# A graph network layer: one gather in 62 through SyncE, 16-bit column indices, columns in two fixed buffers, a square root later on ScalarE

**Profiler page.** One profiled execution on the slowest core, in us unless ns is written; L12 is line 12 of the kernel. 1 busy time (PEld: TensorE's weight loads), 2 busy tenths in 40 slices (PEclk: granted clock), 3 DMA queues, 4 the chain that ended last, 5 costly groups with the idle time before them and its releaser, 6 DMA issues.

```text
span 2040.4 us, 40976 instructions
## 1 busy us (share of the span) xinstructions
PE 1481.9 (73%) x7574; PEld 844.8 (41%) x7574; DVE 1574.1 (77%) x9178; ACT 974.5 (48%) x3641; POOL 1470.1 (72%) x1558
## 2 busy tenths in 40 slices
PE   1588887777767766667667667777777777788887
PEld 1245554344434433334334334444444444344444
DVE  7577776787788787788878878878878778887755
ACT  5245553445455455445454545545544545544433
POOL 7777777777777777777777777777777777777502
PEclk6699998989899999999999999889898898989988
DMA  6622225222222222222222222222222222222101
GB/s 191 125 58 59 58 58 55 56 54 53 54 53 53 58 51 55 54 53 53 54 53 53 53 54 58 53 54 53 53 53 52 53 59 48 58 53 63 41 21 43
DMA packets 171954, 118.82 MB, mean 58 GB/s; under 512 B 34531, under 2 KB 145500, under 8 KB 171708
## 3 DMA queue, kind: packets, MB, share of 16 engines
q0 software_dynamic: 48896, 50.12, 13.8%
q1 hardware_dynamic: 122668, 65.87, 12.1%
q10 hardware_dynamic: 144, 0.63, 0.1%
HBM read 106.68 MB, written 6.40 MB: 55 GB/s over the span
## 4 chain that ended last, share of the span: by engine, by line
DVE 43%; issue 18%; POOL 12%; DVEq 12%; PE 11%; ACT 2%; DMA 1%; POOLq 0%; ACTq 0%
DVE xcol L746 13%; POOL hrow L440 12%; DVE onehot L776 8%; DVE bn L721 7%; DVE cen L734 4%; DVE node_in L705 4%; DVEq L743 4%; DVEq L744 3%; DVEq L696 2%; PE l L946 2%; DVEq L776 1%; PE agg L981 1%; DVE st L730 1%; PE l L964 1%; DVE st L727 1%
## 5 line engine op out<-in xcount | busy, mean ns | idle before, releaser
L440 POOL DMA_INDIRECT hrow<-h_tab,src_tab x1488 | 1410.6, 948 | 453.3 <-issue 450.9
L746 DVE COPY xcol<-node_in x2304 | 343.3, 149 | 203.8 <-issue 172.8
L946 PE MATMUL l<-h,w 128*128 128x512 f32 x392 | 237.1, 689 | 293.5 <-ACT h L548 293.4
L776 DVE TENSOR_SCALAR onehot<-iota,dst_tab,rstd 128x64 f32<-128x64 f32 x1564 | 378.7, 337 | 1.4 <-issue 1.3
L531 ACT ACTIVATE h<-l,w 128x512 f32<-128x512 f32 x196 | 134.5, 686 | 442.6 <-PE l L973 388.8
L981 PE MATMUL agg<-onehot,cen 128*64 128x64 f32 x3128 | 224.5, 225 | 118.4 <-DVE onehot L776 118.1
L981 PEld LDWEIGHTS agg<-onehot,cen 128*64 128x64 f32 x3128 | 197.3, 138 | 158.4 <-DVE onehot L776 144.0
L946 PEld LDWEIGHTS l<-h,w 128*128 128x128 f32 x392 | 60.2, 193 | 455.3 <-ACT h L548 452.8
L512 ACT ACTIVATE xcol<-node_in x2304 | 237.9, 185 | 6.2
L964 PE MATMUL l<-xT,w 128*128 128x512 f32 x392 | 237.3, 692 | 0.0
L995 PE MATMUL l<-h,w 128*128 128x512 f32 x392 | 220.9, 646 | 0.1
(11 more groups left out here) (162 smaller groups left out, 1703.1 us busy)
## 6 DMA issues: line engine op xcount, KB each, us to landing
arow<-in_edge_attr_dram SPq DMA_DIRECT2D x195, 256.0 KB
hrow<-h_tab,src_tab POOLq DMA_INDIRECT x1488
node_in<-zeros SPq DMA_DIRECT2D x1, 3328.0 KB, 25.0
xn<-in_x_dram SPq DMA_DIRECT2D x3, 1024.0 KB, 10.3
h_tab<-hn SPq DMA_DIRECT2D x3, 1024.0 KB
out_dram<-hn SPq DMA_DIRECT2D x12, 256.0 KB, 2.1
nat<-in_src_dram SPq DMA_DIRECT2D x1, 768.0 KB
nat<-in_dst_dram SPq DMA_DIRECT2D x1, 768.0 KB
```

The lines of the kernel that those rows point to most:

```text
L440: pool.indirect_dma_start(out=hrow[0:n, g % SLOTS, j, :], out_offset=None, in_=table, in_offset=bass.IndirectOffsetOnAxis(ap=indices(j)[0: ...
L746: last = nc.vector.tensor_copy(xcol[0:H, bass.ds(m, 1), p:p + 1].rearrange("d o p -> d (o p)"), node_in[H:P, bass.ds(col_rows[p - p0], 1)])
L776: last = nc.vector.tensor_scalar(onehot[:, j, q, :], iota[:, :], dst_tab[:, bass.ds(i * CPG - CPG + q // 2, 1), q % 2:q % 2 + 1], rstd[:, ...
L946: pe.matmul(ps_l2[:, 0:m], wl2[:, :], h1[:, 0:m], start=True, stop=True).then_inc(s_l2, 1)
```

**Old kernel.**

- time, median of 3 runs: 2043.13 us (2040.28 to 2043.64)
- profiled execution, its own time / its span: 2042.25 us / 2040.4 us
- VectorE (DVE) busy: 1574.1 us (77%)
- TensorE (PE) busy: 1481.9 us (73%)
- GpSimd (POOL) busy: 1470.1 us (72%)
- ScalarE (ACT) busy: 974.5 us (48%)
- gathers, line 440: 1410.6 us busy, 948 ns each
- VectorE's column copies, line 746: 2304, 149 ns each; 203.8 us idle before them
- granted TensorE clock, mean: 0.926

**Computes.**

```python
h = relu(layernorm(x))
msg = concat([h[src], edge_attr])                 # 200,000 x 128
msg = mlp1(msg)      # 3 layers of 64 with relu, layer norm, output layer
agg = segment_sum(msg, dst, num_segments=12500)
out = x + h + mlp2(concat([h, agg, u[0]]))
```

**Patch.** SyncE fetches one tile per turn: the last tile of the sixth group of the turn (OWN), 128 rows of 256 bytes, one DMA per row, 16 rows beside each group's attribute load, with the row number read into a register. GpSimd's 62 gathers of a turn become 61. The indices of the columns are read as 16-bit words. xcol has two fixed buffers instead of 18 that are chosen by a register, and VectorE waits before the first column of a turn until the buffer has been read. The columns are split 24, 24, 16, 16, 16, 16, 16 instead of 20, 20, 20, 20, 16, 16, 16 over the first seven groups. ScalarE's square root stands behind the eviction of the second layer in each group instead of ahead of the copy of the attributes.

```diff
--- before.py
+++ after.py
@@ -60,9 +60,11 @@
     LOOPS = (GROUPS - 3 - I1) // LOOP
     TURNS = 2 * LOOPS
     I2 = I1 + LOOPS * LOOP
+    OWN = I1 + 5
+    EACH = P // SLOTS
     COLG = I1 + SLOTS - 1
-    COLUMNS = [(0, 20), (20, 40), (40, 60), (60, 80), (80, 96), (96, 112), (112, 128)]
-    COLS_MOST = 20
+    COLUMNS = [(0, 24), (24, 48), (48, 64), (64, 80), (80, 96), (96, 112), (112, 128)]
+    COLS_MOST = 24
     PAD = -float(1 << 22)
     SLOW = 64
     assert E % SLOW == 0
@@ -84,6 +86,8 @@
 
     HANDED = {}
     for m in range(TURNS):
+        HANDED[OWN + m * SLOTS] = (TILES - 1,)
+    for m in range(TURNS):
         HANDED[COLG + m * SLOTS] = (TILES - 2, TILES - 1)
 
     def taken(g):
@@ -112,11 +116,12 @@
         hn = sb("hn", [P, NBE * HALF, H])
         assert TURNS * P <= NBE * HALF * H
 
-        def source_row(r):
-
-            return hn[r:r + 1, :, :].rearrange("o a d -> o (a d)")[:, 0:TURNS * P].bitcast(i32).rearrange("o (m p) -> o m p", p=P)
-
-        col_src = [source_row(0), source_row(64)]
+        def source_row(r, width=P):
+
+            return hn[r:r + 1, :, :].rearrange("o a d -> o (a d)")[:, 0:TURNS * width].bitcast(i32).rearrange("o (m p) -> o m p", p=width)
+
+        own_src = source_row(32)
+        col_src = [source_row(r, P // 2).rearrange('o m p -> o (m p)').bitcast(mybir.dt.uint16).rearrange('o (m p) -> o m p', p=P) for r in (0, 64)]
         nat = sb("nat", [P, 2, CBLK, CHUNK], i32)
         natf = sb("natf", [P, CBLK, CHUNK])
         base_f = sb("base_f", [P, CBLK])
@@ -126,7 +131,8 @@
         hrow = sb("hrow", [P, SLOTS, TILES, H])
         arow = sb("arow", [P, 2, TILES, H])
         idx = sb("idx", [P, 2, TILES], i32)
-        xcol = sb("xcol", [P, TURNS, P])
+        own = sb("own", [P, 2, 2, H])
+        xcol = sb("xcol", [P, 2, P])
         xT = sb("xT", [P, GROUP])
         h0 = sb("h0", [P, NODES])
         h1 = sb("h1", [P, NODES])
@@ -192,6 +198,7 @@
         s_bad = sem("s_bad")
         s_tstat = sem("s_tstat")
         s_hn, s_hnv = sem("s_hn"), sem("s_hnv")
+        s_own, s_ownix = [sem("s_own0"), sem("s_own1")], sem("s_ownix")
         s_colix, s_cold = sem("s_colix"), sem("s_cold")
         s_tabst = sem("s_tabst")
         s_var, s_root = sem("s_var"), sem("s_root")
@@ -256,6 +263,12 @@
 
             e0 = g * GROUP + (CPG - 1) * CHUNK
             return src[e0:e0 + TURNS * SLOTS * GROUP].rearrange("(o m e) -> o m e", o=1, e=SLOTS * GROUP)[:, :, t:CHUNK:2]
+
+        def tile_halves(g, t):
+
+            e0 = g * GROUP + (CPG - 1) * CHUNK
+            return src[e0:e0 + TURNS * SLOTS * GROUP].bitcast(mybir.dt.uint16).rearrange(
+                "(o m e) -> o m e", o=1, e=2 * SLOTS * GROUP)[:, :, 2 * t:2 * CHUNK:4]
 
         block = ctx.enter_context(nc.Block())
 
@@ -369,11 +382,25 @@
             sp.wait_ge(s_xs, 2 * NBE)
             sp.wait_ge(s_hTc, NBE)
             with nc.allow_non_contiguous_dma("every other value"):
+                sp.dma_start(own_src, tile_sources(OWN, 1)).then_inc(s_ownix, 16)
                 for t in range(2):
-                    sp.dma_start(col_src[t], tile_sources(COLG, t)).then_inc(s_colix, 16)
-            with sp.Fori(33, GROUPS - 2, 2) as g:
-                load_attr(g, 1)
-                load_attr(g + 1, 0)
+                    sp.dma_start(col_src[t], tile_halves(COLG, t)).then_inc(s_colix, 16)
+            sp.wait_ge(s_ownix, 16)
+            own_regs = [sp.alloc_register(f"own_row{c}") for c in range(EACH)]
+            with sp.Fori(0, LOOPS) as n:
+                for k in range(2):
+                    first = OWN + k * SLOTS
+                    for q in range(SLOTS):
+                        load_attr(n * LOOP + (first - 7 + q), (first - 7 + q) % 2)
+                        if q == 0:
+                            sp.wait_ge(s_tra, n * LOOP + (first - LOOP + 1))
+                        sp.reg_load(own_regs, own_src[0:1, bass.ds(n * 2 + k, 1), q * EACH:(q + 1) * EACH])
+                        own_rows = [sp.snap(r, min_val=0, max_val=N - 1) for r in own_regs]
+                        for e in range(EACH):
+                            p = q * EACH + e
+                            sp.dma_start(own[p:p + 1, k, 1, :], h_tab[bass.ds(own_rows[e], 1), :]).then_inc(s_own[k], 16)
+            for g in range(OWN - 7 + TURNS * SLOTS, GROUPS - 1):
+                load_attr(g, g % 2)
             g = GROUPS - 1
             sp.wait_ge(s_trb, g - 1)
             for c in range(TAILC):
@@ -437,8 +464,10 @@
 
             def gather(g, table, indices):
                 for j, n in taken(g):
+                    beside_own = j == TILES - 2 and HANDED.get(g) == (TILES - 1,)
+                    to = own[0:n, (g - OWN) // SLOTS % 2, 0, :] if beside_own else hrow[0:n, g % SLOTS, j, :]
                     pool.indirect_dma_start(
-                        out=hrow[0:n, g % SLOTS, j, :], out_offset=None, in_=table,
+                        out=to, out_offset=None, in_=table,
                         in_offset=bass.IndirectOffsetOnAxis(ap=indices(j)[0:n, :], axis=0)).then_inc(s_hg[g % SLOTS], 16)
 
             for g in range(GROUPS):
@@ -506,10 +535,10 @@
                 def columns(c):
 
                     if cols is not None:
-                        p0, p1, m = cols
+                        p0, p1, m, x = cols
                         half = (p1 - p0) // 2
                         for p in range(p0 + c * half, p0 + (c + 1) * half):
-                            act.activation(xcol[H:P, bass.ds(m, 1), p:p + 1].rearrange("d o p -> d (o p)"),
+                            act.activation(xcol[H:P, x, p:p + 1],
                                            node_in[H:P, bass.ds(col_rows[p - p0], 1)], ACT.Copy)
 
                 if mid:
@@ -523,15 +552,12 @@
                     act.wait_ge(s_tra, i + 1)
                     act.activation(xT[:, 0:taps], ps_ta[:, 0:taps], ACT.Relu).then_inc(s_xa, 1)
                 if cols is not None:
-                    p0, p1, m = cols
+                    p0, p1, m, x = cols
                     act.reg_load(col_regs[0:p1 - p0], col_src[1][:, bass.ds(m, 1), p0:p1])
                     col_rows = [act.snap(r, min_val=0, max_val=N - 1) for r in col_regs[0:p1 - p0]]
                 if opens:
                     act.wait_ge(s_l0, i + 1)
                     act.activation(h0[:, 0:n], ps_l0[:, 0:n], ACT.Relu, bias=bias1[:, 0:1]).then_inc(s_h0, 1)
-                lo, hi = RAW_T if isinstance(i, int) and i + 1 < RAWS else OUT_T, ALLT if mid else OUT_T
-                act.wait_ge(s_var, i + 2)
-                root_step(P, lo, hi).then_inc(s_root, 1)
                 if after:
                     act.wait_ge(s_trb, i + 2)
                     c = chunks_in(i + 1) * P
@@ -546,6 +572,9 @@
                 if opens:
                     act.wait_ge(s_l1, i + 1)
                     act.activation(h1[:, 0:n], ps_l1[:, 0:n], ACT.Relu, bias=bias1[:, 1:2]).then_inc(s_h1, 1)
+                lo, hi = RAW_T if isinstance(i, int) and i + 1 < RAWS else OUT_T, ALLT if mid else OUT_T
+                act.wait_ge(s_var, i + 2)
+                root_step(P, lo, hi).then_inc(s_root, 1)
                 columns(1)
 
             col_regs = [act.alloc_register(f"col{c}") for c in range(COLS_MOST)]
@@ -569,7 +598,7 @@
             with act.Fori(0, LOOPS) as n:
                 for r in range(LOOP):
                     edge_iter(n * LOOP + (I1 + r), (I1 + r) % 2, True, True, None, True,
-                              COLUMNS[r % SLOTS] + (n * 2 + r // SLOTS,) if r % SLOTS < len(COLUMNS) else None, r % SLOTS == SLOTS - 1)
+                              COLUMNS[r % SLOTS] + (n * 2 + r // SLOTS, r // SLOTS) if r % SLOTS < len(COLUMNS) else None, r % SLOTS == SLOTS - 1)
             act.wait_ge(s_flag, 1)
             f = act.value_load(flag[0:1, 0:1], min_val=0, max_val=P)
             for i in range(I2, GROUPS + 1):
@@ -739,11 +768,13 @@
                     nc.vector.scalar_tensor_tensor(xb, hn[:, nodes * HALF:(nodes + 1) * HALF, :], 0.0, xb,
                                                    ALU.max, ALU.add).then_inc(s_xs, 1)
                 if cols is not None:
-                    p0, p1, m = cols
+                    p0, p1, m, x = cols
                     dve.reg_load(col_regs[0:p1 - p0], col_src[0][:, bass.ds(m, 1), p0:p1])
                     col_rows = [dve.snap(r, min_val=0, max_val=N - 1) for r in col_regs[0:p1 - p0]]
+                    if p0 == 0:
+                        dve.wait_ge(s_l0, i - 8)
                     for p in range(p0, p1):
-                        last = nc.vector.tensor_copy(xcol[0:H, bass.ds(m, 1), p:p + 1].rearrange("d o p -> d (o p)"),
+                        last = nc.vector.tensor_copy(xcol[0:H, x, p:p + 1],
                                                      node_in[H:P, bass.ds(col_rows[p - p0], 1)])
                     if p1 == P:
                         last.then_inc(s_cold, 1)
@@ -827,7 +858,7 @@
             dve.wait_ge(s_hTc, NBE)
```

(18 more changed lines are left out.)

**After the run.** The kernel now needs 17.4% more time.

The changed kernel takes 2396.57 us (median of 4 runs, 2393.01 to 2403.69), the one before 2041.77 us in the same comparison. The ratio is 1.1742, with a 95% interval of 1.1709 to 1.1774: 17% slower.

A forecast was written before the change was run, and what follows sets the result against it. VectorE was taken to bound the loop at 80.1 us a turn, GpSimd close behind at 77.7. Compute would gain 54 us, but GpSimd allows 36: 2043 to about 2007, with jitter 2009 us, range 2004 to 2040.

The forecast's parts named there:

- narrower indices may shorten seven register loads: VectorE's column-index loads in a turn: 16-bit words might make seven of them shorter; no separate size given.
- the case in which the copies gained nothing: VectorE's column copies keep their 164 ns, only the register loads gain, and the time stays near 2035 us.
- The strongest way to a slower kernel: SyncE's single-row issues at about 0.55 us: 10.3 us a group, end near 2085 us; slower in all 0.20.
- GpSimd's floor: Gathers in the loop: one fewer of 62 a turn saves 22.5 us; last gather near 1899, last transposes near 1902.
- The copies: VectorE's 128 column copies a turn: fixed buffers remove the computed write address, 30 ns each, 3.8 us a turn.
- The late square root: ScalarE's later square root, in the one group without columns: takes up to 0.6 us a turn off the gain.
- the compute's share: VectorE's turn in the loop: about 3 us less, 80.1 to 77 us, or 54 us over 18 turns.

**Why the prediction was wrong.**

**The main cause.** The 16-bit index words made the kernel slower, by 383.8 us: the whole change took 2396.57 us, the same with 32-bit words 2012.75 us, and the kernel before (2041.77 us) with the 16-bit words alone 2447.76 us. The way is the register load. VectorE reads the node numbers of its columns into 16 to 24 registers in seven of eight groups. Sixteen 32-bit registers take 1.10 us and each further one 64 ns; a 16-bit register takes 224 ns. Per turn the loads last 2 × 5.39 + 5 × 3.59 = 28.7 us instead of 2 × 1.61 + 5 × 1.10 = 8.7 us, and the 20 us of difference are what the loop showed: 96.3 us a turn against 76.3 us. The idle time ahead of VectorE's copies says the same, 543.1 us in all against 183.0 us. VectorE sets the loop's pace and its sequencer can't start the copies before the last register is there, so all of it lies on the path. 18 turns make 360 us; putting the 16-bit loads alone into the kernel before cost 367 us. The other 24 us of the 383.8 are, by difference, an estimate of what the fetch of the narrow words cost in the changed kernel.

**The step that failed** was "narrower indices may shorten seven register loads". I took the width for a matter of bytes and fixed its sign in advance. The sum put the loads at nothing, and the case in which the copies gained nothing let them bring some 8 us (2043 to 2035 us). The runs showed the opposite sign: 20 us a turn more, 360 us in all. No row of the kernel before had a 16-bit load, so the right term would have been an unknown with the largest multiplier in the sum: some 128 registers a turn on VectorE, which itself bounds the loop. At even 20 ns more per register the loop would lose 46 us. The strongest way to a slower kernel that I named was SyncE instead, at 2085 us; the range ended at 2040 us.

**The fetch of the indices**, once, ahead of the loop. Elements of 2 bytes instead of 4 cost another 38.7 us (2447.76 against 2409.09 us, one execution each). Those two kernels moved the same number of packets, 171,954 and 171,955, but in the stretch from 320 to 400 us the DMA engines were busy 73% at 40 GB/s instead of 46% at 53 GB/s. Gathers and attribute loads both came late there: with the 16-bit words alone TensorE waited 18.2 us for gathered rows and 13.7 us for an attribute load right behind the fetch, before the change 6.6 us for gathered rows. The Trainium skill, "DMA: Bandwidth & Descriptors", section Rules for kernel authors, says that a strided last dimension becomes one descriptor per element; the equal packet counts agree. The Trainium skill, on the same page, section Specifications, says that transfers under 512 bytes need a read-modify-write. No run here shows the mechanism; what the runs show is that 2 bytes cost more than 4, though both are far below 512.

**GpSimd's floor** came out nearly as predicted. The prediction let the gathers end at 1898.5 us, since 18 fewer at 1.25 us each are 22.5 us, and the last transposes at 1902 us. With 32-bit words they were at 1902.3 and 1910.5 us, and 2012.75 us stood against the predicted 2009. The chain in that loop still ran over VectorE, at nearly GpSimd's pace. SyncE's tile wasn't tried alone. With the fixed buffers alone the kernel took 2029.01 us, and with SyncE's tile and the new split of the columns besides 2003.88 us: 25.1 us less, where the prediction had 22.5 us for the tile alone.

**The copies held.** The prediction took 30 ns less per copy with a fixed write address, an estimate with no row behind it: 37 ns measured (164 to 127 ns). The reasoning that this makes GpSimd the bound was right: the fixed buffers alone brought 2029.01 us, and TensorE's matmuls then waited 177.6 us in all for gathered rows, the gathers themselves ending at 1920.9 us as before.

**SyncE held.** The prediction feared 0.55 us for each row that SyncE fetches, which would have made it the bound. A row costs it 0.42 us (16 in 6.72 us, the DMA instruction itself 0.228 us of it). With about 1.8 us for the row numbers and 0.4 us for the attribute load, SyncE needs some 9 us of a group of 9.5 us, so it came close.

**The late square root** was priced at up to 0.6 us a turn, in the one group without columns, and counted into the compute's share, which GpSimd's floor was to hide. It wasn't hidden: undoing it, with 32-bit words, brought 2012.75 to 2003.88 us. That these 8.9 us lie near 18 × 0.6 us is luck. With the late square root VectorE waited 132 us for ScalarE in all, but only 16.7 us of them in the loop, 0.9 us a turn, and 34.3 us in the groups behind it, which the prediction left out. The best of the measured mixtures is all of the change but the 16-bit words and the late square root, 1.8% faster than before.

**What to carry to other kernels.**

Register loads that stand ahead of work on the bounding engine belong into the sum with a measured price per register, and a new form of such a load has no price until one has been measured; multiply the unknown by its count before calling it small. A change made of several parts should be summed part by part with a sign left open for each: here the fixed buffers gave 13 us, SyncE's tile with the new split of the columns 25 us, the late square root took 9 us and the 16-bit words took 384 us. A gap that the profile calls "issue" was the engine's own sequencer here, and the chain showed which line.

**What the runs showed of the hardware.**

A register load from SBUF took 1.10 us for 16 32-bit words on VectorE's sequencer, with 64 ns for each word more, and 224 ns per 16-bit word, whether the 16-bit words lay side by side or 4 bytes apart. On ScalarE's it took nearly the same (16 words: 1.01 against 3.36 us). Why, the runs don't show. The Trainium skill, "Runtime: NRT & Kernel Launch", section Instruction fetch mechanics, gives about 200 ns for each register of a load, even in bulk. The Trainium skill, on the same page, section The launch sequence, says that such loads read from HBM. The 224 ns of the 16-bit words from SBUF come close to it, the 64 ns of the 32-bit words lie far below.

Behind an index fetch of 2-byte elements an attribute load took 45 us from its issue until it had landed, and TensorE waited 18.2 us for gathered rows and 13.7 us for the attributes. Behind the same count of 4-byte elements it waited 6.6 us for gathered rows.

A single-row DMA with its row number in a register took SyncE's sequencer 0.42 us, so a tile of 128 rows costs SyncE 54 us, while one indirect DMA costs GpSimd 1.25 us for the same rows. It pays only because SyncE had the time to spare; with the tile it is busy some 9 of 9.5 us in each group.
